# Expert weights loaded in four groups, each behind the landing of the one ahead, and two memsets ahead of eight gathers

## The chip, the cores and the metric

One core of one Trainium2 chip runs the whole program in one launch. Times are device microseconds (us). The kernel before took 2161.27 us, the median of three runs (2157.8 to 2164.25). The engines are named as in the profile: PE is TensorE's matmuls, PEld its weight loads, DVE is VectorE, ACT is ScalarE, POOL is GpSimd and SP is SyncE, which issues DMAs here and computes nothing. PEq, POOLq and SPq are the sequencers of those engines.

## The reference

A cross-attention and then a transformer block with causal self-attention and a mixture of experts, in float32, on 4 sequences of 512 tokens of 512 features. The change is in the last part, the routed experts:

```python
h = rmsnorm(x, ln2_w)                      # 2048 tokens, 512 features
probs = softmax(h @ gate_w.T)              # 16 experts, the best 6 of each token
topv, topi = top_k(probs, 6);  topv = topv / topv.sum()
g = einsum('td,eid->eti', t, eg_w);  u = einsum('td,eid->eti', t, eu_w)     # 352 inner features
routed = einsum('eti,edi,te->td', silu(g) * u, ed_w, cw)                    # cw: topv at its expert, else 0
out = x + routed + shared
```

## The kernel before

The stages run one behind the other, each in a block of its own: cross-attention, self-attention (beside which the expert weights are read, split into a high and a low part in float32r, and written to a tensor `split_weights` in device memory), a second normalisation, the shared expert with the routing tables, and `routed_experts`, the stage of the change. A matrix product is three float32r matmuls (high by high, high by low, low by high), lines 66 to 68.

The routing packs the 2048 x 6 pairs of token and expert into 111 units of 128 rows, each unit of one expert, the units in the experts' order. `routed_experts` goes through the units. For unit n:

- POOL gathers the unit's 128 rows of `normed_rows` (line 1702, DMA queue q0) several units ahead. ACT rearranges them (`move`, line 1831) and copies the high part, DVE turns them and makes the low part.
- PE makes gate and up (`gate_up`, 24 matmuls), then, for the unit ahead, `down` (9 matmuls, line 1767). ACT's Silu and DVE's product (`prod`, line 1904) lie between; PE transposes the product (line 1785), ACT copies its high part and DVE subtracts to the low part (`hT`, line 1908).
- DVE weighs the result, `y` (line 1899), after it has copied the row numbers into `sidx` (line 1897). There are two buffers of each, so this waits until the scatter of two units earlier has landed (line 1896).
- POOL scatters `y` into `out` with an indirect DMA that adds (line 1706, queue q0). Two units can hold the same token, so each scatter waits until the one ahead of it has landed (line 1723). The scatters thus are a chain of their own.

The order on each engine is the order in which the code is written. On DVE the weighing of unit n-1 stands ahead of `hT_lo` of unit n; a DVE that waits for a scatter thus also holds up the `down` of the next unit on PE.

An expert's weights are 4352 columns in two halves, high and low, on 128 partitions. They lie in `ring`, which holds three experts (`SLOTS`). SP loads each expert as 16 pieces of 544 columns (272 KB), eight of the high half and then eight of the low one (line 1695, queue q1). It waits for the expert three earlier to be done (line 1690) and for the expert ahead to have landed (line 1691), and then issues all 16. `ld_ring` counts 16 for each piece that has landed; PE waits for an expert's whole count at line 1774.

At the stage's start POOL issues two gathers into `xg` (line 1729) and six into `xp` (line 1702), and then two memsets, of `carry` and of the last 32 columns of `prod` (lines 1733 and 1734), which nothing else writes. PE waits for both memsets (line 1803) behind the first unit's gate and up.

Of the kernel before, what the change touches and what calls it, by code (L numbers as in the profile page):

```python
# [12 lines left out]
F32 = mybir.dt.float32  # L13
# [8 lines left out]
P = 128  # L22
# [14 lines left out]
I = 352  # L37
NSH = 2
# [7 lines left out]
EW = GU + DN  # L46
# [4 lines left out]
SLOTS = 3  # L51
# [1585 lines left out]
def routed_experts(nc, sem, counters, ps, ident, token_of, weight_of, expert_of, base_of, ends_of, rows, ring, xg, ld_first, ld_x, ld_ring,  # L1637
# [6 lines left out]
    NI = len(IT)  # L1644
    PIECES = 8
    PIECE = EW // PIECES
    LOADED, PER_EXPERT = 48, 16 * 2 * PIECES
    assert EW % PIECES == 0
    TURNS = (UNITS - 5) // 2
# [11 lines left out]
    with ExitStack() as ctx:  # L1661
# [5 lines left out]
        prod = sb("prod5", [P, NI * P])  # L1667
# [7 lines left out]
        carry = sb("carry5", [P, 1])  # L1675
        ps_g, ps_u, ps_x, ps_h, ps_d = ps[0], ps[1], ps[2:4], ps[4], ps[5:7]

        pool_0 = sem("pool_05")
# [3 lines left out]
        @block.sync  # L1682
        def _(sp):
            for i in range(ST):
                sp.dma_start(last_out[:, i, :], last_rows[:, i * D:(i + 1) * D]).then_inc(stored, 16)
            sp.wait_ge(stored, STORED)
            for e in range(1, E):
                if e >= SLOTS:
                    done = sp.value_load(ends_of[0:1, e - SLOTS:e - SLOTS + 1], min_val=0, max_val=UNITS)
                    sp.wait_ge(pe_d, ONE + done)  # L1690
                sp.wait_ge(ld_ring, LOADED + PER_EXPERT * (e - 1))
                for half in range(2):
                    for k in range(PIECES):
                        at, source = (e % SLOTS * 2 + half) * EW + k * PIECE, (NSH + e) * EW + k * PIECE
                        sp.dma_start(ring[:, at:at + PIECE].bitcast(F32), split_w[half][:, source:source + PIECE]).then_inc(ld_ring, 16)
            sp.wait_ge(ld_ring, LOADED + PER_EXPERT * (E - 1))

        @block.gpsimd
        def _(pool):
            def gather(k, index):  # L1700
                b = k // 2 % HELD
                nc.gpsimd.indirect_dma_start(xp[b][:, k % 2, :], None, rows, bass.IndirectOffsetOnAxis(ap=index, axis=0),  # L1702
                                             bounds_check=T + P - 1, oob_is_err=True).then_inc(ld_p[b], 16)

            def scatter(q):
                nc.gpsimd.indirect_dma_start(out, bass.IndirectOffsetOnAxis(ap=sidx[q][:], axis=0), y[q][:], None,  # L1706
                                             bounds_check=T + P - 1, oob_is_err=True,
                                             compute_op=ALU.add).then_inc(added, 16)

            def take_waits(done):  # L1710

                pool.wait_ge(pool_c, ONE + done)  # L1712
                nc.gpsimd.tensor_tensor(carry[:], ident[:, 0:1], ident[:, 0:1], ALU.add).then_inc(pool_c, 1)  # L1713

            def step(m, pair, k, gathers=True):

                if gathers:
                    pool.wait_ge(dve_i, ONE + m - 3)
                    pool.wait_ge(act_m, ONE + MOVES * (pair - 4))  # L1719
                    take_waits(2 * m - 8)  # L1720
                    gather(k, gidx[k % ROUND][:])
                pool.wait_ge(dve_y, ONE + m - 2)
                pool.wait_ge(added, FIRST + 16 * (m - 3))
                if gathers:
                    take_waits(2 * m - 7)
                scatter(1 - k % 2)

            for q in range(2):
                nc.gpsimd.indirect_dma_start(xg[q][:, 1, :], None, rows, bass.IndirectOffsetOnAxis(ap=token_of[:, q + 2:q + 3], axis=0),
                                             bounds_check=T + P - 1, oob_is_err=True).then_inc(ld_x[q], 16)  # L1730
            for k in range(4, 4 + ROUND):
                gather(k, token_of[:, k:k + 1])
            nc.gpsimd.memset(carry[:], 0.0).then_inc(pool_0, 1)
            nc.gpsimd.memset(prod[:, I:NI * P], 0.0).then_inc(pool_0, 1)
            pool.wait_ge(pool_0, 2)
            pool.wait_ge(added, FIRST)
            pool.wait_ge(stored, STORED)
            pool.wait_ge(dve_y, ONE + 1)
            scatter(0)
            with pool.Fori(0, POOL_ROUNDS) as g:  # L1740
                for j in range(ROUND):
                    step(ROUND * g + (4 + j), HELD * g + (4 + ROUND + j) // 2, 4 + ROUND + j)
            for m in range(4 + ROUND * POOL_ROUNDS, UNITS + 3):
                step(m, (m + ROUND) // 2, m + ROUND, gathers=m + ROUND < UNITS)
            pool.wait_ge(added, FIRST + 16 * UNITS)
# [193 lines left out]
def program(nc, x, ctxT, wqkT, bqk, ln1, ln2, wqk, wv, wo, gateT, whole, out):  # L1939
    with ExitStack() as ctx:  # L1940
# [26 lines left out]
        with ExitStack() as stream:  # L1967
# [11 lines left out]
            with ExitStack() as early:  # L1979
# [17 lines left out]
            shared_expert(nc, sem, of_routed, ps, ident, HS, hT, logits, token_of, weight_of, expert_of, base_of, ends_of,  # L1997
                          slab, warm, ring, split_w, tiled(out), stored, xg, rows, ld_first, ld_ring, added, begin, spill)
        routed_experts(nc, sem, of_routed, ps, ident, token_of, weight_of, expert_of, base_of, ends_of, rows, ring, xg, ld_first, ld_xg, ld_ring,
                       added, begin, stored, split_w, out, tiled(out)[NB - 1], last_rows)  # L2000

# [47 lines left out]
```

## Time and profile before

| | us |
|---|---|
| median of three runs | 2161.27 |
| the profiled execution's own time | 2163.06 |
| its span, first to last instruction | 2161.3 |
| PE busy in the span | 2079.7 (96%) |
| DVE, ACT, POOL busy | 1200.2, 1083.6, 969.6 |

The stage of the change begins at about 1412 us of the span and goes to its end. A view of idle time names the instruction that the engine began after it was idle, and what ended the wait; "issue" means that the engine waited for nothing that the profile shows. A row of the chain of waits is a start, a duration and what the time went to; "DMA out<-y,sidx" there is a scatter from its start on POOL to its landing. PEclk is the granted share of TensorE's full clock.

### The profile page before, as it was taken

The page shows a single profiled execution, that of the slowest core. Times are in us where ns is not written, and L with a number is a line of the kernel's source. Part 1 is how long each engine was busy: PE and PEld are TensorE (multiplying, and loading weights), DVE is VectorE, ACT ScalarE, POOL GpSimd, SP SyncE. Part 2 cuts the span into 40 slices and gives each one's busy share as a digit, 9 for nine tenths or more (in the row PEclk, how much of TensorE's full clock was granted, in tenths as well). Part 3 has the DMA queues.
Part 4 walks back from the last instruction along what each step waited for, and adds up shares of the span by engine and source line. Part 5 has one row for each costly group of instructions (what it writes and reads, how often), then busy time and mean ns, then how long its engine had stood idle before and what let it go on. Part 6 is the DMA issues. An engine that isn't in the chain of part 4 may idle for free. (4 is left out here: it accounts for less than half of the span.)

```text
span 2161.3 us, 39406 instructions
## 1 busy us (share of the span) xinstructions
PE 2079.7 (96%) x11422; PEld 1803.0 (83%) x11423; DVE 1200.2 (56%) x2621; ACT 1083.6 (50%) x2760; POOL 969.6 (45%) x992
## 2 busy tenths in 40 slices
PE   7899999999999999999998999989999999999996
PEld 6788888988888898888986777779888988898996
DVE  6756566464655646466467577635444445444553
ACT  6634344343443434344345213247767777777773
POOL 2545454544544455354531414335444445444542
PEclk9999999999999999999999999999999999999998
DMA  3214343443434334343433411086776777677543
GB/s 111 94 69 163 125 141 117 159 160 107 158 118 153 124 134 166 119 138 123 143 131 146 156 68 49 23 292 164 204 198 162 181 206 185 164 188 201 106 78 39
DMA packets 140694, 300.66 MB, mean 139 GB/s; under 512 B 16800, under 2 KB 16800, under 8 KB 138592
## 3 DMA queue, kind: packets, MB, share of 16 engines
q1 hardware_dynamic: 115392, 241.26, 31.8%
q0 software_dynamic: 24960, 58.21, 14.3%
q8 instruction: 27, 0.44, 0.1%
q10 hardware_dynamic: 288, 0.53, 0.1%
q14 instruction: 27, 0.22, 0.0%
HBM read 177.51 MB, written 122.42 MB: 139 GB/s over the span
## 5 line engine op out<-in xcount | busy, mean ns | idle before, releaser
L1831 ACT COPY xm<-xp 32x256 f32<-32x256 f32 x864 | 348.4, 403 | 21.0
L774 POOL TENSOR_TENSOR chunk_hi<-chunk_raw,zero 128x512 fp32r<-128x512 f32 x153 | 159.4, 1042 | 244.3 <-DMA chunk_raw<-in_whole 244.3
L1706 POOL DMA_INDIRECT out<-y,sidx x111 | 178.3, 1606 | 112.6 <-DVE y L1899 48.1
L1005 DVE TENSOR_TENSOR pT_lo<-ps,pT_hi 128x384 fp32r<-128x384 f32 (+2 forms) x256 | 111.2, 455 | 177.0 <-ACT pT_hi L937 172.7
L1713 POOL TENSOR_TENSOR carry<-ident 128x1 f32<-128x1 f32 x202 | 90.9, 450 | 259.1 <-DMA out<-y,sidx 243.3
L776 POOL TENSOR_TENSOR chunk_raw<-chunk_raw,chunk_hi 128x512 fp32r<-128x512 f32 x153 | 197.6, 1292 | 12.0
L923 ACT ACTIVATE prob<-ps,negmax 128x512 f32<-128x512 f32 (+3 forms) x256 | 131.7, 527 | 110.1 <-DVE negmax L967 110.1
L978 DVE SCALAR_TENSOR_TENSOR HS<-ps,rinv,HS 128x512 f32<-128x512 f32 x260 | 176.7, 739 | 2.6 <-PE ps L68 2.6
L1904 DVE TENSOR_TENSOR prod<-ps,silu 128x352 f32<-128x352 f32 x111 | 58.1, 524 | 212.6 <-PE ps L68 209.4
L66 PE MATMUL ps<-ring,xT_0hi 128*128 x448 | 150.1, 335 | 1.2 <-DVE xT_0lo L1882 1.2
L66 PE MATMUL ps<-ring,xT_1hi 128*128 x440 | 147.9, 336 | 0.0
L74 ACT ACTIVATE corner<-ps 128x128 f32<-128x128 f32 x128 | 35.6, 278 | 223.9 <-PE ps L68 223.9
L66 PE MATMUL ps<-wv_or_qk_hi,hT_hi 128*128 128x256 f32 x512 | 145.6, 284 | 0.7 <-PEq L133 0.7
L68 PE MATMUL ps<-wv_or_qk_hi,hT_lo 128*128 128x256 f32 x512 | 144.9, 283 | 0.0
L67 PE MATMUL ps<-wv_or_qk_lo,hT_hi 128*128 128x256 f32 x512 | 144.9, 283 | 0.0
L67 PE MATMUL ps<-ring,xT_0hi 128*128 x448 | 144.3, 322 | 0.0
L68 PE MATMUL ps<-ring,xT_0lo 128*128 x448 | 144.2, 322 | 0.0
L67 PE MATMUL ps<-ring,xT_1hi 128*128 x440 | 142.3, 323 | 0.0
L68 PE MATMUL ps<-ring,xT_1lo 128*128 x440 | 142.1, 323 | 0.0
L66 PE MATMUL ps<-ring,hT_hi 128*128 x333 | 130.9, 393 | 7.1 <-DVE hT_lo L1908 7.1
L937 ACT CAST pT_hi<-ps 128x384 fp32r<-128x384 f32 (+2 forms) x256 | 98.2, 418 | 78.4 <-PE ps L877 78.4
L68 PE MATMUL ps<-ring,hT_lo 128*128 x333 | 131.2, 394 | 0.0
(342 smaller groups left out, 6139.0 us busy)
## 6 DMA issues: line engine op xcount, KB each, us to landing
ring<-split_weights SPq DMA_DIRECT2D x240, 272.0 KB
chunk_raw<-in_whole SPq DMA_DIRECT2D x153, 256.0 KB, 2.7
split_weights<-chunk_hi SPq DMA_DIRECT2D x153, 256.0 KB, 2.4
split_weights<-chunk_raw SPq DMA_DIRECT2D x153, 256.0 KB, 2.6
xg<-in_wqk SPq DMA_DIRECT2D x16, 512.0 KB, 3.7
x_spill<-x SPq DMA_DIRECT2D x4, 1024.0 KB, 4.0
xg<-in_wv SPq DMA_DIRECT2D x8, 512.0 KB, 3.4
xg<-in_wo SPq DMA_DIRECT2D x8, 512.0 KB, 5.0
```

The lines of the kernel that those rows point to most:

```text
L66: nc.tensor.matmul(out, lhs[0], rhs[0], start=start, stop=False)
L67: nc.tensor.matmul(out, lhs[0], rhs[1], start=False, stop=False)
L68: return nc.tensor.matmul(out, lhs[1], rhs[0], start=False, stop=stop)
L774: nc.gpsimd.tensor_tensor(chunk_hi[k][:], chunk_raw[k][:], zero[:].to_broadcast([P, CH]), ALU.add).then_inc(chunk_high, 1)
L776: nc.gpsimd.tensor_tensor(chunk_raw[k][:].bitcast(F32R), chunk_raw[k][:], chunk_hi[k][:].bitcast(F32), ALU.subtract).then_inc(chunk_low, 1)
L923: nc.scalar.activation(prob[i][:], ps_s[i][:, 0:(i + 1) * P], ACT.Exp, bias=negmax[:, s % 2, i:i + 1], accum_out=rsum[:, s % 2, i:i + 1]). ...
L937: nc.scalar.copy(pT[0][:, 0:split, i * P:(i + 1) * P], ps_t[k % 2][:, 0:split * P].rearrange("p (j t) -> p j t", t=P)).then_inc(act_t, 1)
L978: nc.vector.scalar_tensor_tensor(out=hs, in0=ps_w[i][:], scalar=rinv[:, (s - 1) % 2, i:i + 1], in1=hs, op0=ALU.mult, op1=ALU.add).then_inc ...
L1005: nc.vector.tensor_tensor(pT[1][:, 0:split, w], ps_t[k % 2][:, 0:split * P].rearrange("p (j t) -> p j t", t=P), pT[0][:, 0:split, w].bitca ...
L1706: nc.gpsimd.indirect_dma_start(out, bass.IndirectOffsetOnAxis(ap=sidx[q][:], axis=0), y[q][:], None, bounds_check=T + P - 1, oob_is_err=Tr ...
L1713: nc.gpsimd.tensor_tensor(carry[:], ident[:, 0:1], ident[:, 0:1], ALU.add).then_inc(pool_c, 1)
L1831: nc.scalar.copy(xm[b][rows_to, :, g, :], block_of).then_inc(act_m, 1)
```

## The change

An expert's 16 pieces are issued in four groups of four, two of the high half and two of the low one. SP waits ahead of each group until all earlier pieces have landed; for the first group this is the wait of before. The same 16 pieces go to the same places, on the same queue, and PE waits for the same count. On POOL the two memsets stand ahead of the eight gathers.

```diff
+    TOGETHER = 2
...
-                sp.wait_ge(ld_ring, LOADED + PER_EXPERT * (e - 1))
-                for half in range(2):
-                    for k in range(PIECES):
-                        at, source = (e % SLOTS * 2 + half) * EW + k * PIECE, (NSH + e) * EW + k * PIECE
-                        sp.dma_start(ring[:, at:at + PIECE].bitcast(F32), split_w[half][:, source:source + PIECE]).then_inc(ld_ring, 16)
+                for part in range(PIECES // TOGETHER):
+                    sp.wait_ge(ld_ring, LOADED + PER_EXPERT * (e - 1) + 16 * 2 * TOGETHER * part)
+                    for half in range(2):
+                        for k in range(TOGETHER * part, TOGETHER * (part + 1)):
+                            at, source = (e % SLOTS * 2 + half) * EW + k * PIECE, (NSH + e) * EW + k * PIECE
+                            sp.dma_start(ring[:, at:at + PIECE].bitcast(F32), split_w[half][:, source:source + PIECE]).then_inc(ld_ring, 16)
...
+            nc.gpsimd.memset(carry[:], 0.0).then_inc(pool_0, 1)
+            nc.gpsimd.memset(prod[:, I:NI * P], 0.0).then_inc(pool_0, 1)
             for q in range(2):
                 nc.gpsimd.indirect_dma_start(xg[q][:, 1, :], None, rows, bass.IndirectOffsetOnAxis(ap=token_of[:, q + 2:q + 3], axis=0),
                                              bounds_check=T + P - 1, oob_is_err=True).then_inc(ld_x[q], 16)
             for k in range(4, 4 + ROUND):
                 gather(k, token_of[:, k:k + 1])
-            nc.gpsimd.memset(carry[:], 0.0).then_inc(pool_0, 1)
-            nc.gpsimd.memset(prod[:, I:NI * P], 0.0).then_inc(pool_0, 1)
```

SP's queue before, at the first expert that waits for a free slot (`ends_of` tells when an expert is done, `pe_d5` counts PE's units, `ld_ring` the landed pieces):

```order
L1690 REGISTER_ALU
L1695 DMA ring<-split_weights 128x544 [waits ld_ring,pe_d5]
L1695 DMA ring<-split_weights 128x544 x15
L1689 TENSOR_LOAD ends_of
L1689 ISA x2
```

The same place now; the two rows in the middle stand there three times:

```order
L1691 REGISTER_ALU
L1697 DMA ring<-split_weights 128x544 [waits ld_ring,pe_d5]
L1697 DMA ring<-split_weights 128x544 x3
L1697 DMA ring<-split_weights 128x544 [waits ld_ring]
L1697 DMA ring<-split_weights 128x544 x3
...
L1690 TENSOR_LOAD ends_of
L1690 ISA x2
```

One wait with 15 pieces behind it became four with three behind each. On POOL, at the stage's start, before:

```order
L1698 UNCONDITIONAL_BRANCH [waits barrier_Pool_Activation_PE_DVE_SP_gather]
L1729 DMA xg<-normed_rows,token_of 128x512 x2
L1702 DMA xp<-normed_rows,token_of 128x512 x6
L1733 MEMSET carry 128x1
L1734 MEMSET prod 128x32
L1706 DMA out<-y,sidx 2176x512 [waits stored,dve_y,added,pool_05]
```

and now:

```order
L1700 UNCONDITIONAL_BRANCH [waits barrier_Pool_Activation_PE_DVE_SP_gather]
L1730 MEMSET carry 128x1
L1731 MEMSET prod 128x32
L1733 DMA xg<-normed_rows,token_of 128x512 x2
L1704 DMA xp<-normed_rows,token_of 128x512 x6
L1708 DMA out<-y,sidx 2176x512 [waits stored,dve_y,added,pool_05]
```

The memsets moved past all eight gathers, and nothing else moved.

## Rows read from the trace of the kernel before

**Rows 1.** Busy time of each engine in the steady stretch, granted clock, DMA share:

```profile
1450.00:2100.00 650.00, 629.20 (x3601) 578.56 (x3600) 315.28 (x699) 479.05 (x1100) 313.62 (x399) 1.00 0.69 172
```

**Rows 2.** Idle time of PE from 1450 on: who waited for whom, total, times, longest:

```profile
PE ps L1785 <- issue: 14.9, 16, 1.4
PE ps L66 <- DVE hT_lo L1908: 5.7, 7, 1.5
```

**Rows 3.** The scatter's line in two stretches: duration, first and last start:

```profile
L1706 POOL DMA_INDIRECT out<-y,sidx x84: 1579/1581/1712, 1493.2 to 2034.4; - x84
...
L1706 POOL DMA_INDIRECT out<-y,sidx x10: 1580/1581/1586, 2005.6 to 2057.6; - x10
```

**Rows 4.** Chain of waits, 13 steps of PE apart (start, duration, what):

```profile
2054.34 0.33 PE ps L1785 x3
...
2135.29 0.33 PE ps L1785 x3
```

**Rows 5.** Chain of waits, scatters beside loads and without one:

```profile
1590.50 4.79 DMA out<-y,sidx
...
1596.22 8.18 DMA out<-y,sidx
...
1605.32 7.68 DMA out<-y,sidx
...
1813.08 6.16 DMA out<-y,sidx
...
1820.16 7.70 DMA out<-y,sidx
```

**Rows 6.** Instructions in order of time on SP, two loads:

```profile
1596.44 8.91 SPq L1695 DMA_DIRECT2D ring<-split_weights  x16
...
1813.72 8.15 SPq L1695 DMA_DIRECT2D ring<-split_weights  x16
```

**Rows 7.** SP's own waits from 1420 on:

```profile
SPq L1695 <- PE ps L68: 306.5, 13, 28.6
SPq L1691 <- DMA ring<-split_weights: 120.8, 13, 10.1
```

**Rows 8.** DMA queues in 1605.3:1609.9, 1609.9:1613.5 and 1616:1618.8: packets, MB, share:

```profile
q1 hardware_dynamic: 931, 1.80, 104.1%
q0 software_dynamic: 8, 0.02, 0.9%
...
q0 software_dynamic: 219, 0.52, 57.2%
q1 hardware_dynamic: 334, 0.65, 50.3%
...
q0 software_dynamic: 160, 0.33, 89.2%
```

**Rows 9.** DMA issues of the whole span: KB each, median us to landing:

```profile
x_spill<-x SPq DMA_DIRECT2D x4, 1024.0 KB, 4.0
...
out<-HS SPq DMA_DIRECT2D x3, 1024.0 KB, 4.3
...
xg<-normed_rows,token_of POOLq DMA_INDIRECT x4, 5.3
```

**Rows 10.** Instructions in order of time at the stage's start, POOL, DVE and PE:

```profile
1413.40 1.01 POOL L1729 DMA_INDIRECT xg<-normed_rows,token_of  x1 [5.68 <-POOLq L1183]
...
1423.64 0.11 POOL L1733 MEMSET carry<- 128x1 f32 x1
1423.67 0.14 POOL L1734 MEMSET prod<- 128x32 f32 x1
...
1420.58 0.52 DVE L1904 TENSOR_TENSOR prod<-ps,silu 128x352 f32<-128x352 f32 x1 [5.20 <-PE ps L68]
...
1423.86 0.66 PE L1752 MATMUL ps<-ident,xg 128*128 128x128 f32 x4 [3.39 <-POOL prod L1734]
1425.84 0.90 PE L1785 MATMUL ps<-ident,prod 128*128 128x128 f32 x3 [1.32 <-issue]
```

**Rows 11.** Busy time and granted clock of the stretch behind that wait:

```profile
1423.90:1431.60 7.70, 6.38 (x25) 6.15 (x26) 1.25 (x2) 4.65 (x11) 0.00 (x0) 0.56 1.03 388
```

## The prediction

> **What bounds the kernel now.** I read the busy time of the steady stretch first, then PE's idle time, the scatters' starts, the chain of waits and SP's own waits. PE works 629.2 of 650 us at a granted clock of 1.00 [rows 1]; the 20.8 us that it does not work are 23 short gaps, at most 1.5 us each, of which 14.9 us stand before the transposes of the product and 5.7 us wait for `hT_lo` [rows 2]. DVE makes `hT_lo` late because it first waits, for `sidx`, until a scatter has landed. So two chains run side by side: PE's step, (2135.29 - 2054.34) / 13 = 6.23 us a unit [rows 4], and the scatters, one after the landing of the other. Without a load a scatter follows the one ahead after (2057.6 - 2005.6) / 9 = 5.78 us, quicker than PE. From 1493.2 to 2034.4, 83 scatters took 541.2 us, 6.52 us each, slower than PE [rows 3]. What slows them is in the chain of waits: 4.79 us to landing without a load, 8.18 and 7.68 us beside one [rows 5], whose 16 pieces SP had issued from 1596.44 on [rows 6].
>
> 13 loads wait for a free slot [rows 7], all but the first in that stretch. Call E what one load adds to the scatters in all: (541.2 - 83 x 5.78) / 12 = 5.1 us. The scatters keep up with PE as long as E is at most 83 x (6.23 - 5.78) / 12 = 3.1 us. Two buffers of `y` let them trail by about one step, which is caught up at the end: the stretch is 541.2 - 83 x 6.23 = 24.1 us over PE's time, PE's idle time 20.8, so 3.3 us are made good there. PE's idle time is then 12 x (E - 3.1) - 3.3, never below zero; at 5.1 this gives 20.7, as measured. The change is worth what it does to E.
>
> **The groups.** Removed: nothing. Moved: 12 of an expert's 16 issues, each behind one of three new waits for landing. Behind them on SP stand only the next expert's slot wait and its pieces. Today a load takes some 8.5 us to issue [rows 6] and 120.8 / 13 = 9.3 us more until all has landed [rows 7], 17.8 us together, and then SP is idle for 306.5 / 13 = 23.6 us [rows 7]. No row shows a group of four. A transfer of 1024 KB alone lands after 4.0 to 4.3 us [rows 9]; a group is 1088 KB in four issues 0.56 us apart, so 4.3 to 6.0 us; a scatter that crosses it holds the DMA engines for 0.89 x 2.8 = 2.5 us [rows 8]. That is 4.3 to 8.5 us a group, 17 to 34 us a load. I take 5.6, near the lower end, since a scatter meets only part of a group: 22.4 us a load, 4.6 more than today. SP's 23.6 idle us hide that, and even 34 us; without that cover the next load would start later by the difference, and PE needs an expert only after the one ahead of it is done.
>
> A load then lies beside 22.4 / 6.23 = 3.6 scatters instead of two or three. Each pays between nothing and 8.18 - 4.79 = 3.4 us [rows 5]; less than nothing is excluded, since a scatter with no load beside it takes 4.8. E is thus between 0 and 12. The nearest row is the scatter at 1813.08: it began 0.64 us ahead of its load [rows 6], had only that load's first pieces ahead of it, and took 6.16 us, 1.4 too many [rows 5]. The ones that met the queue when it was full paid 2.9 and 3.4. In a full queue 931 packets of the load went by in 4.6 us with almost none of the scatter's, and then both took turns [rows 8]; such a stretch lasts 512 x 4.6 / 931 = 2.5 us with four pieces of 128 packets, and then the queue is empty until SP has seen the landing. I give the first scatter of a load the 1.4. It then lands behind its group; the next one starts 0.9 us later (1605.32 - 1596.22 - 8.18) and has its packets under way about 2 us after that, some 3 us in all, when the next group's 2.5 us are nearly through. I take 0.5 for each of these: E = 1.4 + 2.6 x 0.5 = 2.7, below 3.1. The formula then gives no idle time. I leave 3.0 us, since loads come at unequal distances, and take 20.8 - 3.0 = 17.8 us as gained. What is late next is PE itself.
>
> **The memsets.** PE is idle for 3.39 us until the memset of `prod` is done at 1423.8, though it needs that only behind the gate and up, which ended at 1423.86 - 3.39 = 1420.47, and the product was ready at 1420.58 + 0.52 = 1421.1 [rows 10]. Put first, the two memsets end about 10 us earlier and this wait goes. They delay the gathers by 0.11 + 0.14 = 0.25 us, 0.3 with the step between. The first gather lands at about 1413.40 + 5.3 + 0.3 = 1419.0 [rows 9, 10], 1.5 us before PE asks; without this cover 0.3 us would be lost. The 1.32 us before the transposes of the product [rows 10] are register loads and stay. Behind the wait the granted clock is 0.56 over 7.70 us [rows 11], which costs 7.70 x 0.44 = 3.4 us of work. Elsewhere gaps of up to 1.5 us left the clock at 1.00 [rows 1, 2], so I count the drop as a result of the long wait and let it go as well; the bound on the other side is that it stays. Gained: 3.4 + 3.4 = 6.8 us, 3.4 at least. The first scatter comes as much earlier, so the scatters do not eat it.
>
> **Sum.** 17.8 + 6.8 = 24.6 us. The profiled execution took 2163.06 us, so 2138.5; the median of the runs shown is 1.8 us below that execution, so 2136.7: I forecast 2137 us. With E between 0 and 3.4, and the clock's drop there or not, this case reaches from 2132 to 2143.
>
> **Rivals.** (a) Every one of the 3.6 scatters meets a group as the one at 1813.08 met its load: E = 3.6 x 1.4 = 5.0, as much as today, idle time 19.5 us. Only 1.3 + 6.8 = 8.1 us are gained: 2153. For it: a group ends about as often as a scatter starts (5.6 and 5.8 us), so the two can lock in step. Against it: a scatter that was held up starts its successor late in a group, as above. Between this and the forecast lie E of 3.6 to 4.6, 2139 to 2151.
>
> (b) Slower. The price of a scatter depends on there being a load in the queue, not on how much of it; then each of the 3.6 pays today's 5.1 / 2 = 2.55, E = 9.2, and PE is idle 12 x 6.1 - 3.3 = 69.9 us, 49 more than now, at the same gaps; less 6.8 this is 42 us more: 2203. It is slower than before from E = 5.1 + 6.8 / 12 = 5.7 on, 1.6 us a scatter. For it: scatters beside a load pay 2.9 and 3.4 whether they begin with it or 6 to 9 us later [rows 5, 6]. Against it: the one at 1813.08, which paid half. The Trainium skill points the same way (DMA: Bandwidth & Descriptors, Queues, rings and completion order): a DMA engine goes round its queues and takes one packet from each, so that what stands further back in one queue would not matter to the other. The trace agrees for part of the time only: the two queues took turns, 219 to 334 packets, but before that 931 packets passed against 8 [rows 8], which depends on what was queued.
>
> (c) The clock drops at the start all the same: 3.4 us less, 2140, inside the forecast's own range. (d) The waits pass too early or change nothing: 2161 less 6.8, 2154. Against it: at each new wait only the pieces counted can be in flight, so the count is full when the last has landed.
>
> **Chances.** The forecast 0.60, E in between 0.17, (a) 0.10, (d) and anything else within today's time 0.07, (b) 0.06. A measurement of this kernel tells a change from none at about 0.3%, 6.5 us. Faster by more than that, below 2154.8: the forecast, the cases in between and over half of (a), 0.83; within it 0.11; slower 0.06. The range 2131 to 2154 holds the forecast, the cases in between and half of (a), about 8 in 10.
>
> **What would show it.** SP's loads as four runs of four pieces, 20 to 26 us a load; scatters beside a load at 5 to 6.5 us to landing, none at 8; the mean distance of scatters in the stretch near 6.23; PE's idle time in it under 6 us; no wait of the transposes for the memset, and a clock of 1.00 at the stage's second unit. The prediction is wrong if scatters beside groups still take 7 us or more, or if PE waits for an expert's weights.

## The result, and the profile after

The changed kernel takes 2127.0 us (median of four runs, 2125.5 to 2129.9) against 2160.2 us in the runs beside it: a ratio of 0.9846, 95% interval 0.9826 to 0.9866. That is 33 us faster where 24 were forecast, and below the range of 2131 to 2154. The profiled execution took 2129.89 us with a span of 2128.2, against 2163.06 and 2161.3 before. Intervals compare the executions within 1.5% of a kernel's fastest, which leaves out three of the changed kernel's 18 executions in all, at 2157 to 2161 us (a fourth, at 2150 us, is in); one of the three is taken up under the experiments.

The row that answers to [rows 1] (the steady stretch: length, then busy time and count of PE, PEld, DVE, ACT and POOL, granted clock, DMA share and GB/s):

```profile
1450.00:2100.00 650.00, 650.00 (x3762) 605.09 (x3761) 327.05 (x723) 496.39 (x1140) 316.17 (x400) 1.00 0.72 178
```

PE is never idle in it; the 23 gaps of [rows 2] are gone. But look at the counts: 3762 matmuls in 650.00 us of busy time, 0.173 us each, where [rows 1] has 3601 in 629.20, 0.175 each. The busy time of before was itself longer than it had to be. How much, the chain of waits tells, which has PE's transposes of the product once a unit in both kernels. From the third unit to the last but one, before (its other end is the second of [rows 4]):

```profile
1441.60 0.33 PE ps L1785 x3
```

and after:

```profile
1436.10 0.33 PE ps L1787 x3
...
2102.37 0.33 PE ps L1787 x3
```

Those are 107 steps: 2135.29 - 1441.60 = 693.69 us before, 666.27 after, and 107 x 6.227 = 666.3. The stalls cost 27.4 us, not the 20.8 us of idle time, and all of it has come back. What the other 6.6 us were shows in the chain of before, here in a step with two gaps, one of 0.7 us ahead of the first row and the one of 1.01 us:

```profile
1614.71 0.49 PE ps L66
...
1617.03 1.01 issue
1618.04 0.54 PE ps L1785 x3
...
1624.50 0.33 PE ps L1785 x3
```

The first matmul behind a wait takes 0.49 us of the chain where its neighbours take 0.23, and the three transposes 0.54 in place of 0.33. This counts as busy. Over the 23 gaps it comes to 6.6 / 23 = 0.29 us each.

The loads after, SP in order of time (start, duration of the issues, line, count), the four groups of one expert:

```profile
1585.61 1.82 SPq L1697 DMA_DIRECT2D ring<-split_weights  x4
...
1593.76 1.84 SPq L1697 DMA_DIRECT2D ring<-split_weights  x4
...
1599.75 1.75 SPq L1697 DMA_DIRECT2D ring<-split_weights  x4
...
1606.65 1.83 SPq L1697 DMA_DIRECT2D ring<-split_weights  x4
```

And the scatters beside them on POOL, with the small addition that runs once a scatter has landed:

```profile
1589.27 1.59 POOL L1708 DMA_INDIRECT out<-y,sidx  x1 [0.58 <-ACT xm L1833]
...
1595.19 0.18 POOL L1715 TENSOR_TENSOR carry<-ident 128x1 f32<-128x1 f32 x1 [2.20 <-DMA out<-y,sidx]
1596.03 1.58 POOL L1708 DMA_INDIRECT out<-y,sidx  x1 [0.66 <-issue]
...
1601.67 0.19 POOL L1715 TENSOR_TENSOR carry<-ident 128x1 f32<-128x1 f32 x1 [2.36 <-DMA out<-y,sidx]
1602.43 1.59 POOL L1708 DMA_INDIRECT out<-y,sidx  x1 [0.57 <-ACT xm L1833]
```

From a scatter's start to the addition 5.9 and 5.6 us go by, against 8.3 and 7.8 beside the load of 1596.44 in [rows 5]. Why, the two DMA queues show. Packets, MB and share in the stretches 1592 to 1594.5, 1595.5 to 1598, 1599.5 to 1601 and 1603.5 to 1604.5 of the changed kernel (q1 carries the loads, q0 the scatters and gathers):

```profile
q0 software_dynamic: 156, 0.36, 76.1%
q1 hardware_dynamic: 22, 0.04, 4.0%
...
q1 hardware_dynamic: 398, 0.77, 89.3%
...
q0 software_dynamic: 114, 0.24, 89.3%
...
q1 hardware_dynamic: 177, 0.34, 95.3%
q0 software_dynamic: 2, 0.00, 1.1%
```

A group and a scatter take turns in this execution: a scatter starts 2.3 to 3.7 us after the group's first issue, its own packets begin some 2.5 us later (none in 1595.5 to 1598), and they pass in the pause in which SP waits for the group to land. In [rows 8] there was no such pause, and scatter and load packets ran through each other.

The stage's start, PE and POOL in order of time, the rows that answer to [rows 10]:

```profile
1413.03 0.10 POOL L1730 MEMSET carry<- 128x1 f32 x1 [5.08 <-POOLq L1183]
1413.06 0.12 POOL L1731 MEMSET prod<- 128x32 f32 x1
1413.79 1.02 POOL L1733 DMA_INDIRECT xg<-normed_rows,token_of  x1 [0.61 <-issue]
...
1413.07 1.07 PE L1754 MATMUL ps<-ident,xg 128*128 128x128 f32 x8 [1.17 <-PEq L1183]
...
1422.06 0.60 PE L1754 MATMUL ps<-ident,xg 128*128 128x128 f32 x4
1422.91 0.55 PE L1787 MATMUL ps<-ident,prod 128*128 128x128 f32 x3 [0.25 <-DVE prod L1906]
```

The wait for the memset is gone, and ahead of the transposes of the product PE now idles 0.25 us, until DVE's `prod`, in place of 1.32. In before's trace the stage's first transposes begin at 1412.74, and the third unit's product is transposed 1441.60 - 1412.74 = 28.86 us later; after, 1436.10 - 1413.07 = 23.03 us. The start gave 5.8 us. The clock in two stretches of the changed kernel, the first new, the second that of [rows 11], and in one of the kernel before, ahead of [rows 11]:

```profile
1414.00:1421.40 7.40, 6.18 (x23) 6.05 (x22) 1.29 (x2) 1.27 (x3) 5.86 (x6) 0.54 0.89 292
...
1423.90:1431.60 7.70, 7.70 (x49) 7.27 (x48) 3.13 (x7) 5.37 (x14) 0.55 (x2) 1.00 0.71 229
...
1415.00:1417.80 2.80, 2.78 (x9) 2.79 (x10) 0.38 (x1) 0.00 (x0) 2.19 (x3) 0.50 0.86 229
```

The drop behind the wait is gone; the drop at the stage's first matmuls lasts longer than before. Together the drops cost 2.80 x 0.50 + 7.70 x 0.44 = 4.8 us before and 7.40 x 0.46 = 3.4 us after.

The account: 27.4 us of stalls and 5.8 us at the start are 33.2, the spans differ by 33.1.

### The profile page after: what moved, and what is told of

It is laid out like the page before. It is cut to its first block and busy times, and to the rows that moved or that the text cites. A ratio compares the mean times of both kernels' runs of the same rounds, so it can differ in the third digit from the quotient of the medians.

```text
span 2128.2 us, 39406 instructions
## 1 busy us (share of the span) xinstructions
PE 2071.9 (97%) x11422; PEld 1803.5 (85%) x11423; DVE 1199.4 (56%) x2621; ACT 1082.7 (51%) x2760; POOL 964.0 (45%) x992
## 5 line engine op out<-in xcount | busy, mean ns | idle before, releaser
L1715 POOL TENSOR_TENSOR carry<-ident 128x1 f32<-128x1 f32 x202 | 48.3, 239 | 213.5 <-DMA out<-y,sidx 116.8
L1901 DVE TENSOR_SCALAR y<-ps,weight_of 128x512 f32<-128x512 f32 x111 | 83.3, 751 | 96.9 <-PE ps L68 96.9
```

Source lines behind the costliest of these rows:

```text
L1901: nc.vector.tensor_scalar(y[q][:], ps_d[q][:], weight_of[:, bass.ds(n, 1)], None, ALU.mult).then_inc(dve_y, 1)
```

## The experiments

**Each part alone.** The memsets alone: the changed kernel with the load of before.

```
 wait until expert e-1 has landed
-for each group of four: wait until the groups ahead have landed, issue it
+issue all 16 pieces
```

> The memsets alone, with an expert's 16 pieces issued at once as before. Theory (the groups take away the stalls of the scatters, worth 27 us; the memsets take away the wait at the stage's start, worth 5.5 us): 2154.7 us, PE idle for about 20 us between 1450 and 2100 as before, scatters beside loads still at 7.5 to 8.3 us. Rival (the earlier start shifts the scatters against the loads, and that is what removes stalls): under 2145 us.

Measured: 2151.8 us against 2156.3 of the kernel before on the same chip, ratio 0.9973 (0.9962 to 0.9985). Its steady stretch, as in [rows 1], has the stalls still:

```profile
1450.00:2100.00 650.00, 628.13 (x3589) 576.51 (x3588) 314.49 (x698) 477.05 (x1096) 312.62 (x396) 1.00 0.68 172
```

The groups alone: the two memsets moved back behind the gathers.

> The groups of four alone, the memsets behind the gathers as before. Theory: 2127.0 + 5.5 = 2132.5 us, the wait of 3.4 us for the memset is back, no idle time of PE between 1450 and 2100. Rival (the start matters for the stalls): over 2140 us.

Measured: 2133.3 us against the same 2156.3, ratio 0.9882 (0.9865 to 0.9899). 0.9973 x 0.9882 = 0.9855, within the interval of both together: the parts add, and neither needs the other. The time of the memsets alone was 3 us under the expected one, as the kernel before was 4 us faster on this chip.

**Waits or order?** The changed kernel without the three waits inside an expert; the pieces keep the new order, two of each half in turn.

```
-sp.wait_ge(ld_ring, LOADED + PER_EXPERT * (e - 1) + 16 * 2 * TOGETHER * part)
+if part == 0:
+    sp.wait_ge(ld_ring, LOADED + PER_EXPERT * (e - 1))
```

> The memsets ahead and the pieces in the new order (two of the high half, two of the low, and so on), but all 16 issued at once, without the three waits. Theory (the waits do it): as with the memsets alone, 2154.7 us. Rival (the order of the pieces, which spreads the reads over both halves of the weights, does it): 2127 us.

Measured: 2154.5 us against 2156.3, ratio 0.9988 (0.9975 to 1.0001). No gain from the order; the waits do it.

**Is anything left?** Pieces of 8 columns for experts 3 to 15, whose weights are then not loaded.

```
+size = PIECE if e < SLOTS else 8
-ring[:, at:at + PIECE] <- split_w[half][:, source:source + PIECE]
+ring[:, at:at + size] <- split_w[half][:, source:source + size]
```

> The changed kernel with the pieces of experts 3 to 15 cut from 544 columns to 8, so that from the third load on almost no bytes of weights move; those experts' weights are therefore not loaded. Theory (in the changed kernel PE sets the pace from the second unit to the last, so what is left of the contention costs nothing): 2127 us, within 2 us. Rival (the contention that is left still costs): 2122 us or less.

Measured: 2126.5 us, ratio 0.9854 (0.9838 to 0.987) against 0.9846 of the changed kernel. Taking away nearly all load traffic gives nothing beyond it: where the scatters fall into the pauses, PE sets the pace, and what contention is left is hidden.

**How large a group, and why.** The changed kernel again, then two groups of eight, eight groups of two, and a window of four without pauses, all on one chip beside a kernel before of 2158.4 us.

> The changed kernel once more, as the mark for the runs of the same call. Both theories: as it was measured first, 2127 us within 3 us, with no idle time of PE between 1450 and 2100.

Measured: 2128.0 us, ratio 0.988 (0.9845 to 0.9916).

```
-TOGETHER = 2
+TOGETHER = 4
```

> Two groups of eight pieces. Theory (a scatter pays for the pieces that are queued at once): between the changed kernel and one with all 16 at once, idle time of PE of 5 to 15 us between 1450 and 2100, 2135 to 2148 us. Rival (any pause in the load is enough, whatever the size of a group): 2127 us.

Measured: 2167.3 us (2164.8 to 2170.9), ratio 1.0046 (1.0029 to 1.0063). Both expectations missed: two groups of eight are slower than all 16 at once. The scatter's line from 1493 to 2035 (count, duration, first and last start), and landing times (shortest, median, longest):

```profile
L1708 POOL DMA_INDIRECT out<-y,sidx x83: 1585/1586/1718, 1492.6 to 2034.0; - x83
...
DMA to landing us min/median/max: 4.6/4.9/8.6
```

82 scatters in 541.4 us, 6.60 each; E by the prediction's formula is (541.4 - 82 x 5.78) / 12 = 5.6 us, over the 5.1 of before. Eight pieces are 1024 packets, by [rows 8] an estimated 1024 x 4.6 / 931 = 5.1 us of load without a pause, and that holds up a scatter in full: those that begin 2.1 to 3.1 us behind a group of eight take 8.0 to 8.6 us to landing in this trace, behind a group of four 4.6 to 6.1 us (the changed kernel on the same chip). A load also lasts longer, some 22 us against 18 before.

```
-TOGETHER = 2
+TOGETHER = 1
```

> Eight groups of two pieces. Theory: a scatter beside a load pays under 0.5 us, a load takes some 35 us, and as PE sets the pace already, nothing is gained: 2127 us. Rival (each group costs the scatter that it meets about as much as a group of four, and now there are twice as many): idle time of PE is back, 2140 us or more.

Measured: 2127.9 us, ratio 0.9865 (0.9849 to 0.9882), the same as fours. Its scatters, in the same form:

```profile
L1708 POOL DMA_INDIRECT out<-y,sidx x87: 1585/1586/1866, 1495.7 to 2030.8; - x87
...
DMA to landing us min/median/max: 4.6/5.1/6.2
```

The longest takes 6.2 us, and PE is not idle from 1450 to 2100. Then the window:

```
-wait until the groups ahead have landed; issue four pieces
+for each piece: wait until the piece four ahead of it has landed; issue it
+when all 16 have landed: add 16 x 16 to ld_ring        # PE waits for it as before
```

> Never more than four pieces in flight, but no pause: each piece is issued as soon as the one four ahead of it has landed (four semaphores in turn; SP then counts the expert as landed for PE). Theory A (what counts is how much is queued at once): like the groups of four, 2127 us, no idle time of PE. Theory B (what counts are the pauses, in which the queue is empty and a scatter passes): scatters beside loads pay 1.5 us and more, idle time of PE of over 5 us, 2135 us or more.

Measured: 2163.7 us, ratio 1.0024 (0.9997 to 1.005).

```profile
L1716 POOL DMA_INDIRECT out<-y,sidx x83: 1585/1585/1720, 1495.0 to 2032.9; - x83
...
DMA to landing us min/median/max: 4.6/4.9/8.2
```

E is (537.9 - 82 x 5.78) / 12 = 5.3 us. Four pieces in flight without a pause cost the scatters as much as sixteen. Theory A has fallen: it is not the amount that is queued. Theory B stands so far that without pauses there is no gain; that pauses are not enough, the next traces show.

**Fours and pairs, and the start.** On one chip (before: 2160.5 us):

> The changed kernel, as the mark for the two runs behind it. Both theories: 2127 us within 3 us.

> Eight groups of two once more. Theory (PE sets the pace from the second unit on, and half the group leaves more room before it no longer does): 2127 us as with fours, the longest scatter beside a load at about 6 us against 7. Rival (the smaller groups cost something that three rounds did not show): 2130 us or more.

Measured: fours 2125.5 us, ratio 0.9832 (0.9819 to 0.9845); pairs 2125.2 us, ratio 0.9836 (0.9823 to 0.9848). No difference in the executions that are compared; the longest scatter of the pairs takes 6.3 us. But two of the seven executions of the fours took 2157.1 and 2160.7 us, and the trace is of the latter. Its steady stretch, the scatters' line with landing times, and then, beside one load, SP's first three groups and the scatters:

```profile
1450.00:2100.00 650.00, 624.82 (x3549) 569.62 (x3548) 309.22 (x687) 472.74 (x1086) 306.19 (x394) 1.00 0.72 175
...
L1708 POOL DMA_INDIRECT out<-y,sidx x82: 1585/1586/1718, 1495.1 to 2033.1; - x82
...
DMA to landing us min/median/max: 4.5/5.2/8.0
...
1585.37 1.77 SPq L1697 DMA_DIRECT2D ring<-split_weights  x4
...
1592.92 1.75 SPq L1697 DMA_DIRECT2D ring<-split_weights  x4
...
1600.43 1.75 SPq L1697 DMA_DIRECT2D ring<-split_weights  x4
...
1585.53 1.58 POOL L1708 DMA_INDIRECT out<-y,sidx  x1 [0.58 <-issue]
...
1592.81 0.18 POOL L1715 TENSOR_TENSOR carry<-ident 128x1 f32<-128x1 f32 x1 [4.19 <-DMA out<-y,sidx]
1593.58 1.59 POOL L1708 DMA_INDIRECT out<-y,sidx  x1 [0.58 <-ACT xm L1833]
...
1600.52 0.18 POOL L1715 TENSOR_TENSOR carry<-ident 128x1 f32<-128x1 f32 x1 [3.90 <-DMA out<-y,sidx]
```

The stalls are back at a granted clock of 1.00: 25.2 us of idle time, and E = (538.0 - 81 x 5.78) / 12 = 5.8 us, more than the 5.1 of before. The pauses are there, but a scatter starts 0.2 and 0.7 us after its group, where in the changed kernel's first trace it starts 2.3 to 3.7 us after it; its packets then run among the group's (in 1590 to 1592.5 the loads' queue moved 151 packets and the scatters' 164), and it takes 7.3 and 6.9 us to the addition. The rest of this trace agrees: 28 scatters that begin from 0.3 us ahead of a group to 1.3 us behind it take 6.8 us to landing in the mean, the 20 that begin 1.6 to 3.3 us behind one 5.4. The profiled execution of the groups alone (2169.3 us, the other four 2130 to 2133) shows the same, E = 5.7. What sets the phase between groups and scatters in an execution, no run here shows. The pairs took 2123 to 2128 us in all nine executions, and 2124 to 2128 in five more of the kernel that follows; so few do not prove that it can't happen to them. The third kernel on this chip keeps PE at work in the pauses at the stage's start:

```
+6 transposes of ident behind the last unit of the stage ahead
+8 transposes of ident behind the first 8 of the routed stage
```

> Eight groups of two, and 14 transposes of the identity on PE that nobody reads: six behind the stage ahead, eight behind the first transposes of the routed stage, in stretches in which PE waits for others. Theory (the clock's drop at the stage's start, 3.4 to 6.8 us at half speed, follows from these pauses, and is what is left of the start's cost): no drop there, 1.7 to 3.4 us less, 2124.5 us. Rival (it comes all the same, or the transposes take as long as they save): 2127 us.

Measured: 2125.7 us, ratio 0.9839 (0.9827 to 0.9852), no gain over the pairs. Its profiled execution has no drop of the clock at the stage's start, but that of the pairs beside it has none either, so this does not tell whether the transposes do anything. What is left of the start's cost stays open.

**What a stall costs.** With the 8-column pieces, so with next to no load traffic, the scatters are delayed on POOL (a memset of `spare_in` at the stage's start comes with it).

```
 wait until the scatter ahead has landed
-carry = ident[:, 0:1] + ident[:, 0:1]        # 128x1
+spare = spare_in + spare_in                  # 128x512, then 128x768, then 128x1024
 scatter
```

> What a stall of PE costs, with no contention: the kernel with the 8-column pieces (the weights of experts 3 to 15 are not loaded), and ahead of each scatter on POOL the addition of 128x1 replaced by one of 128x512, some 0.86 us longer. A scatter then follows the one ahead after some 6.64 us in place of 5.78, 0.41 us over PE's step, and PE loses about 97 x 0.41 - 6 = 34 us: 2160 us. Theory (a stall costs PE its idle time and some 0.3 us more, in which the first matmuls behind it last longer): the rows of idle time show under 15 of these 34 us. Rival (idle time is the whole price of a stall): they show 30 us or more.

Measured: 2131.4 us. It missed: of the 0.86 us that the addition took longer, a part fell into the 0.6 us that POOL had been idle ahead of a scatter (0.17 us now), and a scatter's distance came to 6.2 us, PE's own step. With larger additions:

> As the kernel with the addition of 128x512 ahead of each scatter (no load traffic from the third expert on, its weights are not loaded), now with 128x768: some 1.5 us in place of 1.03, which had made a scatter's distance 6.2 us, just PE's step. Now about 6.69 us; PE loses 101 x 0.46 - 6 = 41 us, 2168 us. Theory (a stall costs idle time and some 0.3 us more): PE's idle time in the steady stretch shows under 25 of them, the rest stands in longer matmuls. Rival (idle time is the whole price): it shows 38 us or more.

> The same with 128x1024, some 2.0 us: a distance of 7.2 us, PE loses 101 x 0.97 - 6 = 92 us, 2219 us. Theory: the difference between PE's loss and its idle time is about 0.3 us for each gap, as in the kernel before (6.8 us for 23 gaps), so some 30 us for a gap in each of 100 steps, 60 for two. Rival: idle time within 3 us of the loss.

Measured: 2195.6 and 2237.3 us. The scatters from 1500 to 2000 us, then PE's busy time in that stretch (first of the columns), 128x768:

```profile
L1710 POOL DMA_INDIRECT out<-y,sidx x73: 1795/1850/1862, 1501.7 to 1998.0; - x73
...
1500.00:2000.00 500.00, 461.66 (x2616) 419.20 (x2615) 233.82 (x509) 348.58 (x801) 335.78 (x291) 1.00 0.46 77
```

and 128x1024:

```profile
L1710 POOL DMA_INDIRECT out<-y,sidx x69: 1842/1853/1862, 1499.4 to 1997.7; - x69
...
1500.00:2000.00 500.00, 451.56 (x2454) 391.61 (x2452) 242.54 (x479) 326.56 (x749) 344.47 (x275) 1.00 0.44 73
```

The first: 72 steps in 496.3 us, against 72 x 6.227 = 448.3; PE loses 48.0 us, of which 38.3 show as idle time. The second: 68 steps in 498.3 us against 423.4; 74.9 lost, 48.4 idle. 9.7 and 26.5 us stand in longer matmuls, 0.13 and 0.39 us a step. Idle time is not the whole price of a stall. The first expectation missed all the same, since more of the loss shows as idle time than the "under 25" that it gave: PE was idle only 36 times in those 72 steps, some 1 us each, so the rest is 0.27 us a gap. In the second there were 70 gaps, 0.38 us each. The times themselves were longer than expected (the distances came to 6.89 and 7.33 us).

## Why the prediction was right or wrong

**The price of the stalls: wrong, and the cause of the miss.** The step failed where the prediction put PE's loss at its idle time, 20.8 us. The same rows had the better number: the scatters' stretch was 24.1 us over PE's time, and the prediction explained the difference to 20.8 away as time made good at the end. That its formula gave 20.7, "as measured", was no test, as the 3.3 us in it are that difference. Counted from PE's own steps the loss is 27.4 us: the gaps and 0.3 us for each of the 23, in the first matmuls behind it, which last longer; why they do, no run here tells apart. The delayed kernels show the same with almost no load beside, at 0.27 and 0.38 us a gap. The Trainium skill says of busy time (Trainium Kernel Development and Optimization, Performance Expectations): matmul busy time is a bad metric for how close a kernel is to roofline, because matmuls are pipelined. The trace agrees: 0.175 us of busy time a matmul before, 0.173 after. The 3.0 us of idle time left as a margin were the other part; none remained. Of the 27.4 us the sum had 17.8, 9.6 too few. The start was 1.0 too large, and the median lies 2.9 us below the profiled execution instead of 1.8: 9.6 - 1.0 + 1.1 = 9.7, the whole distance from 2136.7 to 2127.0.

**E: the number held where the phase was right, the reason did not.** Forecast was 2.7 us a load; from the landings in the changed kernel's trace, each less 4.8 us and summed over the scatters beside a load, it is 2.6, with 4.3 scatters a load in place of 3.6; the trace of the same kernel beside the other group sizes gives 2.6 as well. In the execution of 2160.7 us it is 5.8. The 2.6 is under 3.1, so PE sets the pace, as forecast, and the mean distance of scatters is PE's step. But the prediction gave the price to how much of the load is queued ahead of a scatter. The window of four fell: never more than four pieces in flight, and the scatters pay 5.3 us. Rival (b) had that part right, a load in the queue cost a scatter about the same with four pieces in flight as with sixteen; what it left out is that groups leave times with no load in the queue, and that scatters can fall into step with them. The order of events that the prediction worked out (a held-up scatter has its packets under way about 3 us after landing, when the group is through) is what the queues show in the first trace. That it holds from one group to the next is not certain, and the forecast had no term for that: its number is in part luck of the phase.

**A group's length: too short.** 5.6 us were taken, a load of 22.4. The groups above start 8.2, 6.0 and 6.9 us apart, and in the mean a load's last packet runs some 26 us after its first issue (some 18 before). It stays hidden behind SP's 23.6 us; SP still waits 163.4 / 12 = 13.6 us a load for PE.

**The start: two terms wrong that nearly cancel.** 6.8 us were forecast, 5.8 measured. The wait of 3.4 us and the drop of the clock behind it are gone, as forecast; but the earlier drop, which the prediction did not look at, lasted longer in this execution (0.54 over 7.4 us), so that of the 3.4 us for the clock only 4.8 - 3.4 = 1.4 came back. The 1.32 us that the prediction took for register loads that stay fell to 0.25. 3.4 + 1.4 + 1.1 = 5.9: that the sum missed by 1 us only is luck. The gathers come 0.4 us later than before and nothing waits for them.

**Signs.** In the first trace: PE's idle time under 6 us: none. Clock of 1.00 at the second unit: yes. Scatters at 5 to 6.5 us: nearly all; the longest, at the first group of one load, took 7.5, above the forecast 6.5. In the execution of 2160.7 us 13 of 82 took 7 us or more, which is the prediction's own sign of being wrong.

**Rivals.** (a) came in some executions: groups and scatters locked in step at E = 5.8, dearer than its 5.0, in the one of 2160.7 us and, with the groups alone, of 2169.3 us; whether the executions of 2150.4, 2157.1 and 2160.8 us were of this kind, no trace shows. It had been given 0.10. (d) did not come: without the three waits the time was 2154.5 us, with them the stalls of the first trace were gone.

## What to carry to other kernels

A long prefetch slowed small transfers on another queue here as long as it ran without a pause; bounding what was in flight did not help, and pauses did, for the transfers that fell into them. Groups of 2 MB made it worse than no cut; groups of 1 MB (1088 KB, against a scatter every 5.8 us) took the stalls away in most executions, but 4 of 18 took 2150 to 2161 us; groups of 0.5 MB cost nothing more, and none of their 14 executions was late. So take the smaller group where the consumer has the slack, run a kernel often enough to see whether it has two outcomes, and read a trace of each.

Price a stall of TensorE from the distance of its own steps, not from the idle time in the profile: here each gap cost 0.27 to 0.38 us beyond it.

## What was not expected of the hardware

Cutting a load in two made it slower than not cutting it: 1.0046 (1.0029 to 1.0063). A load that never has more than four pieces of 272 KB in flight holds up a scatter of another queue to 8.2 us, as sixteen do (8.4 us in the kernel with the memsets alone, 4.8 without a load). And the same program with the same groups gave a load's cost to the scatters of 2.6 us in two traces and 5.8 in a third, with PE's granted clock at 1.00 from 1450 to 2100 in all three.
